# Eight-layer kernel: the last layer's queries prepared one tile at a time, its first tile's row maxima taken as one early block, and the shared-key layer's keys split before its queries

**Profiler page.** How to read it: one execution, slowest core, us unless ns; L and a number is a source line. 1 busy time by engine, 2 the same in 40 slices (tenths; PEclk the granted TensorE clock), 3 DMA queues, 4 the chain that set the end, 5 groups by cost and what they waited for, 6 DMA issues and landing times.

```text
span 748.0 us, 10710 instructions; the slowest of 8 cores (741.6 to 748.0 us)
## 1 busy us (share of the span) xinstructions
PE 639.4 (85%) x4010; PEld 379.8 (51%) x4010; DVE 403.7 (54%) x845; ACT 282.3 (38%) x457; POOL 140.6 (19%) x233
## 2 busy tenths in 40 slices
PE   7999986769999999769988779998975999844988
PEld 5346865324444478633444448644863244431567
DVE  2675435659888443448872622481324787444412
ACT  2732121136677831212766132045200277520620
POOL 3605011212461101021130311020001112140100
PEclk9989987669999999955999779979986599976999
DMA  8840005420100000642117005000404000234000
GB/s 242 215 129 1 0 13 63 59 27 2 61 4 2 3 0 1 77 70 25 58 32 86 1 2 71 14 3 5 61 0 62 3 2 2 34 50 45 3 1 14
DMA packets 27635, 28.83 MB, mean 39 GB/s; under 512 B 8264, under 2 KB 24136, under 8 KB 26944
## 3 DMA queue, kind: packets, MB, share of 16 engines
q1 hardware_dynamic: 26512, 25.66, 19.5%
q0 software_dynamic: 1072, 2.49, 2.1%
HBM read 13.64 MB, written 0.26 MB: 19 GB/s over the span
## 4 chain that ended last, share of the span: by engine, by line
PE 69%; DVE 16%; DMA 5%; ACT 4%; issue 3%; SPq 1%; POOL 1%; DVEq 0%; ACTq 0%
PE pv L901 10%; PE score L877 10%; PE row L701 9%; PE row L826 8%; PE score L701 8%; PE score L961 6%; DVE peaks L1284 6%; PE row L979 6%; DMA stacks<-part 2%; PE row L708 2%; DMA stacks<-peak_part 2%; PE row L912 2%; PE score L966 1%; DVE exact L1398 1%; SPq L682 1%
## 5 line engine op out<-in xcount | busy, mean ns | idle before, releaser
L1284 DVE TENSOR_REDUCE peaks<-row 128x1 f32<-128x512 f32 (+3 forms) x352 | 199.2, 616 | 54.8 <-PE row L826 32.5
L1525 ACT ACTIVATE probs<-score 128x1024 f32<-128x1024 f32 (+1 forms) x168 | 165.1, 984 | 88.9 <-PE score L877 62.9
L826 PE MATMUL row<-stacks 96*128 96x512 bf16 (+3 forms) x352 | 123.1, 416 | 31.0 <-DMA stacks<-part 21.6
L877 PE MATMUL score<-stacks 99*128 99x256 bf16 (+1 forms) x672 | 110.4, 280 | 10.0 <-DMA stacks<-peak_part 9.5
L901 PE MATMUL pv<-probs,values 128*17 128x256 f32 (+1 forms) x1344 | 103.5, 381 | 6.0 <-ACT oT L1546 4.1
L877 PEld LDWEIGHTS score<-stacks 99*128 99x128 bf16 x672 | 59.8, 101 | 64.8 <-issue 46.4
L826 PEld LDWEIGHTS row<-stacks 96*128 96x128 bf16 x352 | 36.3, 105 | 71.7 <-DVE peaks L1284 39.6
L701 PE MATMUL score<-nT,wide 128*128 128x256 f32 x240 | 60.8, 400 | 4.6 <-DVE exact L1189 3.0
L1677 POOL TENSOR_TENSOR peak_rest<-peak_rest,peak_part 8x128 f32<-8x128 f32 x44 | 18.4, 418 | 244.9 <-ACT peak_rest L1538 244.8
L1341 DVE SCALAR_TENSOR_TENSOR silu_g<-silu_g,score 128x512 f32<-128x512 f32 x28 | 19.2, 687 | 74.9 <-ACT silu_g L1562 37.5
L701 PEld LDWEIGHTS score<-nT,wide 128*128 128x128 f32 x240 | 47.2, 201 | 14.6 <-issue 8.1
(11 more groups left out here) (186 smaller groups left out, 770.6 us busy)
## 6 DMA issues: line engine op xcount, KB each, us to landing
stacks<-part SPq DMA_DIRECT2D x81, 128.0 KB
stacks<-peak_part SPq DMA_DIRECT2D x132, 2.0 KB
stacks<-in_ff_ug SPq DMA_DIRECT2D x1, 2048.0 KB, 15.7
stacks<-part POOLq DMA_DIRECT2D x15, 128.0 KB, 4.7
stacks<-in_ff_down SPq DMA_DIRECT2D x1, 1024.0 KB, 9.9
wide<-in_mod_in SPq DMA_DIRECT2D x1, 1024.0 KB, 8.7
wide<-in_mod_up SPq DMA_DIRECT2D x1, 1024.0 KB, 11.5
wide<-in_mod_down SPq DMA_DIRECT2D x1, 1024.0 KB, 13.9
```

Of the source, the lines that this page charges most:

```text
L826: last = nc.tensor.matmul(b.t[:, 0:keys - k0], queries(l, s, g)[0:STACK, h, t * P:t * P + P], keys_of(l)[0:STACK, head_of_keys(kind, h), k ...
L877: last = nc.tensor.matmul(bt[:, c, q0:], keys_of(l)[0:STACK + 3, head_of_keys(kind, h), kt * P:kt * P + P], queries(l, s, g)[0:STACK + 3, ...
L1284: ins = nc.vector.tensor_reduce(peaks[:, m // 4 % 2, h % 4, t:t + 1], b.t[:, 0:keys], AX.X, ALU.max, negate=True)
L1525: nc.scalar.activation(probs[:, n % 2, :, q0:], b.t[:, :, :].rearrange("p a (b t) -> p (a b) t", b=2)[:, :, q0:], ACT.Exp, scale=(8.0 if M ...
```

**Timings so far.**

- time, median of 3 executions: 748.37 us (748.07 to 749.91)
- profiled execution: its time, its span: 749.79 us, 748.0 us (slowest core)
- PE / DVE / ACT / POOL busy: 85% / 54% / 38% / 19%
- chain that ended last: PE 69%, DVE 16%, DMA 5%, ACT 4%
- 570 to 580 us (front of layer 6 ends): PE busy 2.00 us, DVE 6.02 us, DMA 98 GB/s
- 580 to 590 us: PE busy 8.54 us, DVE 8.48 us, granted clock 0.50
- 670 to 680 us (front of layer 7 ends): PE busy 0.00 us, DVE 0.69 us, DMA 118 GB/s
- 690 to 700 us: PE busy 9.51 us, DVE 8.18 us, granted clock 1.00

**Task.**

```python
# layer 6: all heads share one key and one value head
qkv = x @ w_attn
q = qkv[..., :H * hd].reshape(B, T, H, hd).transpose(0, 2, 1, 3)
k = qkv[..., H * hd:(H + 1) * hd].reshape(B, T, 1, hd).transpose(0, 2, 1, 3)
v = qkv[..., (H + 1) * hd:].reshape(B, T, 1, hd).transpose(0, 2, 1, 3)
...
q = q * cos + _rotate_half(q) * sin
k = k * cos + _rotate_half(k) * sin
scores = jnp.matmul(q, jnp.swapaxes(k, -1, -2)) * hd ** (-0.5)
attn = jax.nn.softmax(scores, axis=-1)
out = jnp.matmul(attn, v)
return out.transpose(0, 2, 1, 3).reshape(B, T, E) @ w_out

# layer 7: causal attention, then a gated MLP that it modulates
x = _rmsnorm(hidden_states, ln1_w)
scores = jnp.einsum('bqhd,bkhd->bhqk', q, k) / np.sqrt(HD).astype(np.float32)
scores = jnp.where(causal, scores, jnp.finfo(scores.dtype).min)
probs = jax.nn.softmax(scores, axis=-1)
attn = jnp.einsum('bhqk,bkhd->bqhd', probs, v).reshape(b, s, d) @ Wo.T
mod = MOD_SCALE * jnp.tanh(attn @ A)
...
return residual + mlp_out
```

**Change tried.** Three things change. In layer 7 each half's own query tile is transposed, projected (128 columns), split and stacked with its half, where both tiles were done together (256 columns) with the second half; the query stack of layer 7 is laid out by tiles. All 16 heads of layer 7's tile 0, which needs only the first half's keys, have their maxima taken as an early block, which is transposed and sent as one block of 16 heads (`first_peaks`, three DMAs); the ahead stages and the steps of layer 7 handle tile 1 alone, and its groups of four heads send tile 1's rows. In layer 6 the stages of the keys (projection, rest, second, parted) all come before those of the queries, and 8 heads are early instead of 4.

```diff
-SPLIT = {4: 8, 6: 4}
+SPLIT = {4: 8, 6: 8, 7: HEADS}
...
-        parts = [(l, s, "k")] + [(l, 0, "q")] * (s == HALVES - 1)
-        stages = [("nT_own",)] * (s == HALVES - 1)
-    for name in ("projection", "rest", "second", "parted"):
-        stages += [(name, *p) for p in parts]
+        stages = [("nT_own", s)]
+    names = ("projection", "rest", "second", "parted")
+    if kind == "shared":
+        stages += [(name, *p) for p in parts for name in names]
+    else:
+        stages += [(name, *p) for name in names for p in parts]
...
+def own_first(m):
+
+    return split(m) and ORDER[m][0] == LAST
+
+
+def row_tiles(m):
+
+    return range(1, HT) if own_first(m) else range(HT)
+
+
+def early_tiles(m):
+
+    return range(1) if own_first(m) else range(HT)
...
+            if g == len(SPANS) - 1:
+                plan.append(("first_peaks",))
...
+        q_last = q_flat[0][:, 0:2048].bitcast(BF16).rearrange("p (t h q) -> p t h q", t=HT, h=HEADS)
...
+        peaks_last = sb("peaks_last", [P, HEADS])
+        rest_last = sb("rest_last", [HEADS, P])
+        part_last = sb("part_last", [HEADS, 3, P], BF16)
...
+        def query(m, rows, t):
+
+            l, s, g, h = ORDER[m]
+            if l == LAST:
+                return q_last[0:rows, t, h, :]
+            return queries(l, s, g)[0:rows, h, t * P:t * P + P]
...
+        def peak_row(q, r):
+
+            l, s, g, j = QUAD_LIST[q]
+            row = slice(STACK + r, STACK + r + 1)
+            if l == LAST:
+                return q_last[row, HT - 1, 4 * j:4 * j + 4, :]
+            return queries(l, s, g)[row, 4 * j:4 * j + 4, :]
...
+            if l == LAST and what == "q":
+                return DK * P
...
+                def nT_own_(s):
+                    b = ring("nT_own", s)
                     b.wait_free(pe)
-                    pe.wait_ge(*own_ready.at(HALVES - 1))
-                    to_channels(b, nrm_own, 0).then_inc(*b.fill("nT_own", "act"))
+                    pe.wait_ge(*own_ready.at(s))
+                    for c in range(DK):
+                        last = nc.tensor.transpose(b.t[:, c * P:c * P + P], nrm_own[:, s, c * P:c * P + P], ident[:, :])
+                    last.then_inc(*b.fill(("nT_own", s), "act"))
...
-                    src, cols = (nT_own, slice(0, H)) if own else (nT, tokens(s))
+                    src, cols = (nT_own, slice(s * P, s * P + P)) if own else (nT, tokens(s))
...
+                    if l == LAST and t == HT - 1 and h == 0:
+                        wait_stacked(pe, l, 1, "k")
+                        wait_stacked(pe, l, 1, "q")
                     b = ring("rows", m, t)
-                    k0, keys = H if split(m) else 0, last_key(l, s, t)
+                    k0, keys = H if split(m) and l != LAST else 0, last_key(l, s, t)
...
+                    for t in early_tiles(m):
                         b = ring("early", m, t)
                         b.wait_free(pe)
-                        nc.tensor.matmul(b.t[:, 0:H], queries(l, s, g)[0:STACK, h, t * P:t * P + P],
-                                         keys_of(l)[0:STACK, head_of_keys(MIXED[l], h), 0:H], start=True, stop=True)\
-                            .then_inc(*b.fill(("early", m, t), "dve"))
+                        last = nc.tensor.matmul(b.t[:, 0:H], query(m, STACK, t),
+                                                keys_of(l)[0:STACK, head_of_keys(MIXED[l], h), 0:H], start=True, stop=l != LAST)
+                        if l == LAST:
+                            last = nc.tensor.matmul(b.t[:, 0:H], ident_b[:, :], own_mask[:, 0, :, :].rearrange("p u k -> p (u k)"),
+                                                    start=False, stop=True)
+                        last.then_inc(*b.fill(("early", m, t), "dve"))
...
+                def first_peaks():
+                    b, m = ring("first_peaks"), FIRST[LAST, 0, 0] + HEADS - 1
+                    b.wait_free(pe)
+                    pe.wait_ge(*ring("early", m, 0).dve.at(("early", m, 0)))
+                    nc.tensor.transpose(b.t[0:HEADS, 0:P], peaks_last[:, :], ident[:, :]).then_inc(*b.fill("first_peaks", "act"))
...
+                            pe.wait_ge(*last_in.at("rows"))
...
+                            dst, src = dst.rearrange("p (t q) -> p t q", q=P), q_last[0:STACK + 3, q0 // P:, h, :]
...
-                            row_scores(m, 0)
-                            row_scores(m, 1)
+                            for t in row_tiles(m):
+                                row_scores(m, t)
...
+                    ins = nc.vector.tensor_reduce(peak_of(m, t), b.t[:, 0:keys], AX.X, ALU.max, negate=True)
+                    if l == LAST or not (split(m) and h % 4 == 3 and t == HT - 1):
...
+                        nc.vector.tensor_reduce(early_of(m, t), b.t[:, 0:H], AX.X, ALU.max, negate=True)\
...
+                def first_peaks_out():
+                    b = ring("first_peaks")
+                    act.wait_ge(*b.filled.at("first_peaks"))
+                    nc.scalar.activation(part_last[:, 0, :], b.t[0:HEADS, 0:P], ACT.Copy)
+                    nc.scalar.activation(rest_last[:, :], b.t[0:HEADS, 0:P], ACT.Copy).then_inc(*b.act.next("first_peaks"))
...
+                def own_out(s):
+                    b = ring("nT_own", s)
+                    act.wait_ge(*b.filled.at(("nT_own", s)))
+                    nc.scalar.activation(nT_own[:, :, s * P:s * P + P], b.t[:, 0:DK * P].rearrange("p (c t) -> p c t", c=DK),
+                                         ACT.Copy).then_inc(*b.act.next(("nT_own", s)))
...
+                    if name == "first_peaks":
+                        pool.wait_ge(*ring("first_peaks").act.at("first_peaks"))
+                        m, p = rest_last[:, :], part_last[:, :, :]
+                        alone(pool_link, "last", nc.gpsimd.tensor_tensor, m, m, p[:, 0, :], ALU.subtract)
+                        alone(pool_link, "last", nc.gpsimd.tensor_copy, p[:, 1, :], m)
+                        alone(last_parts, "parts", nc.gpsimd.tensor_tensor, p[:, 2, :], m, p[:, 1, :], ALU.subtract)
...
+                        sp.wait_ge(*last_parts.at("parts"))
+                        for r in range(3):
+                            sp.dma_start(q_last[STACK + r:STACK + r + 1, 0, :, :], part_last[:, r, :]).then_inc(*last_in.next("rows", 16))
```

More of the change, by code:

```diff
@@ L348, in make_ring @@
         if m is not None:
-            for t in range(HT):
+            for t in row_tiles(m):
                 take(("rows", m, t), at + t, at + t)
         if name == "early":
-            for t in range(HT):
+            for t in early_tiles(*args):
                 take(("early", *args, t), at + t, at + t)
@@ L356, in make_ring @@
             take((name, *args), at + 2, 10 * PLAN.index(("rest", *args)))
-        if name in ("nT", "hT", "c", "values", "out", "rank", "nT_own", "fold_down", "wo_a"):
+        if name in ("nT", "hT", "c", "values", "out", "rank", "nT_own", "fold_down", "wo_a", "first_peaks"):
             take((name, *args), at + 2, at + 2)
@@ L512, in build @@
         peaks = sb("peaks", [P, 2, 4, HT])
-        early_peaks = sb("early_peaks", [P, max(SPLIT.values()), HT])
+        early_peaks = sb("early_peaks", [P, max(n for l, n in SPLIT.items() if l != LAST), HT])
+        peaks_last = sb("peaks_last", [P, HEADS])
+        rest_last = sb("rest_last", [HEADS, P])
+        part_last = sb("part_last", [HEADS, 3, P], BF16)
         peak_rest = sb("peak_rest", [4 * HT, 2, P])
@@ L574, in build @@
         own_ready = signal("own_ready")
+        last_parts = signal("last_parts")
+        last_in = signal("last_in")
         first_part = signal("first_part")
@@ L629, in queries, with quad_peaks, peak_of, early_of @@
             return q_pairs[s][:, HEADS * g:HEADS * g + HEADS, :] if MIXED[l] == "local" else q_alone[s]
+        def query(m, rows, t):
[3 more added lines that the diff above has]
+            return queries(l, s, g)[0:rows, h, t * P:t * P + P]
+        def quad_peaks(q):
+            v = peaks[:, q % 2, :, :].rearrange("p h t -> p (h t)")
+            return v[:, 0:4] if QUAD_LIST[q][0] == LAST else v
+        def peak_of(m, t):
+            if ORDER[m][0] == LAST:
+                return quad_peaks(m // 4)[:, m % 4:m % 4 + 1]
+            return peaks[:, m // 4 % 2, m % 4, t:t + 1]
+        def early_of(m, t):
+            n = m - span(m)[0]
+            return peaks_last[:, n:n + 1] if ORDER[m][0] == LAST else early_peaks[:, n, t:t + 1]
+        def quad_rows(q):
+            return slice(0, 4 if QUAD_LIST[q][0] == LAST else 4 * HT)
+        def peak_row(q, r):
[4 more added lines that the diff above has]
+            return queries(l, s, g)[row, 4 * j:4 * j + 4, :]
         def values_at(l):
@@ L678, in stack @@
                     dst = q_pairs[s][rows, :, :]
+                elif l == LAST:
+                    dst = q_last[rows, s, :, :]
                 else:
@@ L721, in nT_ @@
                     to_channels(b, nrm, HT * s).then_inc(*b.fill(("nT", l, s), "act"))
```

(66 more changed lines are left out.)

**Predicted.** The prediction took a chain to bound the kernel: all engines wait for the last stack transfers, then VectorE's maxima. Layer 7's 6.5 us and layer 6's 3 us made 9.5, kept as 8.5: 740 us, range 735.5 to 744.5.

**After the run.** Faster: a run takes 0.74% less time than it did.

Against the kernel before, the changed kernel's time has the ratio 0.9926, 95% interval 0.9903 to 0.9948: 748.37 us become 742.8 us, 5.5 us less (3.9 to 7.3). In a second comparison, on another chip, the ratio was 0.9905 (0.9864 to 0.9946). The profiled execution took 742.8 us with a span of 741.0 us on its slowest core, core 0; PE was busy for 87% of it, DVE for 55%. In some executions the cores of one die run at a lower granted clock and the time is some per cent longer; times and ratios here leave those out.

What follows compares the result with a forecast made beforehand.

Steps and rivals of the forecast that it cites:

- stretch of low clock: Both layers: scores move to where the granted clock was still 0.50, so 8.5 us of the 9.5 us sum is kept.
- Shorter query transfers: Layer 7, second half's stack: six of twelve transfers halved give 3.3 us, shorter transposes and projections ahead another 0.5 us.
- Only the second tile in the stages ahead: Layer 7, first row to first scores: maxima need 7 us instead of 10.96, but peak rows limit the gain to 3 us.
- Steps without the first tile: Layer 7, behind the first scores: five steps without tile 0 save about 1 us.
- Extra work of the first half: Layer 7: the first half's added query work costs about 1 us ahead of the second half.
- the reordered keys: Layer 6: key transfers leave earlier and unload the final burst by up to 1.5 us, taken as 1 us.
- the four added early heads: Layer 6: eight maxima fall from 0.63 to 0.34 us, the added eight fit in 4.98 us idle: 2 us.
- the reading of the wait: Before the first rows: all engines wait for the last stack transfers of a layer's second half; layer 6 idles 4.98 us.

**Why the forecast held in sum, and where its steps were wrong.**

The forecast was 740 us, 8.5 us less (6.5 from the last layer and 3 from layer 6, less 1 for a stretch of low clock), in a range of 735.5 to 744.5 us. The terms given for the last layer add up to 6.8 us, not 6.5. The time came out at 742.8 us, a ratio of 0.9926 (0.9903 to 0.9948) to the kernel before.

**The main cause.** The last layer's first scores start 5.6 us sooner behind its second half's normalisation (31.5 us instead of 37.1, medians of eight cores): 3.2 us because the second half's stacks land sooner, and 2.4 us because behind the landing only the second tile's maxima are left, while the first tile's 16 run in the wait for it. That part of the change alone gave a ratio of 0.9928 (0.9885 to 0.9971). Made to wait for the second half's stacks, the same 16 maxima took 6.4 us of VectorE after the landing and put the first scores back by 6.6 us; the ratio to the kernel before was then 0.9965 (0.9928 to 1.0001), whose interval still overlaps that of the whole change. Layer 6's part alone gave 0.9954 (0.9930 to 0.9978).

**Shorter query transfers: right in size.** Six of twelve 128 KB transfers halved and shorter projections ahead were put at 3.3 and 0.5 us, together 3.8. Normalisation to first row went from 26.0 to 22.8 us, 3.2 us. With the early block made to wait, so that nothing but the transfers could hold the first row matmul, the stack landed 22.1 to 22.7 us behind the normalisation: the gain belongs to the transfers and the shorter work ahead of them, which no run separates, and not to the block.

**Only the second tile in the stages ahead: right, and limited as foretold.** The forecast let the DMA of the peak rows (the row maxima sent into the query stack) cap the gain at 3 us. First row to first scores went from 11.17 to 8.74 us, 2.4 us, and the wait that ended last ahead of the scores was the DMA of the peak rows: at 683.04 us, 3.0 us behind their first issue at 680.05.

**Steps without the first tile: right.** The five steps that no longer carry the first tile were put at about 1 us. Where the clock was not below 1.00 behind the last layer's first scores, its attention took 25.2 us before and 24.1 us after.

**Extra work of the first half: too dear.** Put at 1 us, it cost 0.4 us (6.3 to 6.65 us between the last heads turned and the normalisation).

**Layer 6: the sum was near, both of its terms wrong.** The forecast gave the reordered keys 1 us and the four added early heads 2 us. In the changed kernel layer 6's first scores start 3.7 us sooner (29.4 to 25.7 us behind the key rotation, VectorE's first instruction on the second half's keys). But with the keys first and the early heads left at four they started 4.5 us sooner (24.9 us). So the reordering gave 4.5 us, and the added early heads took 0.8 us away; what they would have given with the wait still there, no run shows. The step that failed is the reading of the wait. It was taken as one burst of key and query transfers of the second half that must all land. The layer's first rows need the second half's keys, but only the first half's queries. In the kernel before, the stages of keys and queries alternated, so the key's third part, a transfer of 64 KB, was made late and issued as the sixth of seven on SyncE's queue, 12.3 us behind the key rotation (562.25) and behind five query transfers of 128 KB. The timeline and then the chain of waits of that kernel have it; in the chain a DMA's time runs from its issue to its landing:

```profile
571.46 4.33 SPq L682 DMA_DIRECT2D stacks<-part  x7
```

```profile
573.93 0.59 SPq L682
574.57 6.31 DMA stacks<-part
580.97 0.38 PE row L826
```

It took 6.31 us to land. Key transfers of that size on GpSimd's queue took 2.4 us ahead of this burst, and 4.6 us in it (the DMA issues of GpSimd from 563 to 570 us, then from 572.4 to 574 us):

```profile
stacks<-part POOLq DMA_DIRECT2D x3, 64.0 KB, 2.4
stacks<-part POOLq DMA_DIRECT2D x2, 64.0 KB, 4.6
```

The Trainium skill, "DMA: Bandwidth & Descriptors", section "Queues, rings and completion order", says that each DMA engine consumes the descriptors of one queue's ring in their order. The trace agrees with that rule, as the key's transfer landed only when the burst was nearly over (574.57 + 6.31 = 580.88), but does not single it out: the 4.6 us on the other queue show that sharing the engines with the burst delays a transfer too. With the keys first it was issued at 563.97 us, 3.1 us behind the key rotation and ahead of all query transfers, and the waits of TensorE hold no DMA any more between 560 and 588 us. Changed kernel, waits of TensorE (us in total, times, longest):

```profile
PE row L914 <- ACT values L1595: 3.2, 1, 3.2
PE score L764 <- DVE exact L1270: 1.5, 1, 1.5
PE row L914 <- DVE early_peaks L1378: 0.7, 1, 0.7
```

With the wait gone there was no idle time left for early heads. Each added head costs two maxima of 0.34 us early and saves only the difference between 0.63 and 0.34 us, twice, later: four heads cost 8 x 0.34 = 2.7 us and save 8 x 0.29 = 2.3 us, and one more joining instruction of 0.17 us comes on top. That is a loss of 0.6 us by this count. Measured, the first row came 2.7 us later and the way from it to the first scores was 1.9 us shorter: 0.8 us.

**What the earlier starts gave back.** On the median cores the stretches sum to 8.5 us. Part of each earlier start falls into a time when TensorE still runs at its low level. Layer 6's attention behind its first scores grew from 57.0 to 58.5 us. On the slowest core its first steps cost this, scores, row maxima's matmuls and value product making one step (chain of waits, changed kernel; the clock was 0.50 in the first three lines and 1.00 in the last three):

```profile
586.81 0.85 PE score L958 x4
587.66 0.85 PE row L894 x2
...
590.22 0.99 PE pv L982 x8
...
594.01 0.54 PE score L958 x4
594.56 0.43 PE row L894 x2
594.99 0.56 PE pv L982 x8
```

A step takes 2.69 us at 0.50 and 1.53 us at 1.00, so a microsecond of steps moved into the slow stretch gives back 0.43 us. The cores bear this price out. Behind layer 6's first scores the clock was at 0.50 for 2.2 to 5.6 us in the kernel before and for 3.5 to 7.2 us in the changed one. If 0.43 us is taken off for each of these microseconds, the attention is 55.9 to 56.0 us long on all 16 cores traced without the last layer's part of the change (the kernel before, and layer 6's part alone), and 55.4 to 55.5 us on all 48 traced with it. So on the median core 2.0 us were given back here, and 0.5 us came from the last layer's part; why that part shortens layer 6's steps is not shown.

The last layer shows the same on some cores only. Its first scores to its end took 24.1 to 24.6 us on six cores of the changed kernel, 25.8 on one and 27.0 on the slowest, where the clock was still low. Windows of the slowest core, and then of core 3:

```profile
675.00:680.00 5.00, 4.76 (x17) 1.96 (x16) 4.34 (x7) 0.42 (x2) 1.09 (x3) 0.50 0.01 2
680.00:685.00 5.00, 4.40 (x19) 2.05 (x18) 2.85 (x5) 0.89 (x3) 1.14 (x4) 0.50 0.02 4
685.00:690.00 5.00, 5.00 (x38) 2.52 (x36) 1.73 (x3) 2.61 (x5) 0.96 (x3) 0.57 0.00 0
```

```profile
675.00:680.00 5.00, 3.85 (x17) 1.47 (x16) 4.32 (x7) 0.69 (x4) 1.11 (x3) 0.78 0.00 0
680.00:685.00 5.00, 3.98 (x42) 2.40 (x41) 2.67 (x4) 2.70 (x6) 1.16 (x4) 1.00 0.02 4
```

On the slowest core 6.6 us of it ran at 0.50, worth 2.8 us at the same price. In the kernel before, the clock was back at 1.00 ahead of the last layer's first scores on every core, and this stretch took 25.2 to 25.6 us on all. The forecast allowed 1 us for the low clock, which was too little; the profile shows 2.0 us in layer 6 and up to 2.9 us more on a core of the last layer, and the metric is the slowest core. That this is all of the 3 us between the forecast and the first measurement is argued, not shown: the measured intervals are 3 us wide and more, a second comparison, on another chip, gave 0.9905, which is 7.1 us of 748.37, and adding matmuls to keep TensorE busy in the last layer's wait only moved the slow stretch onto the scores. That the sum came out near is in part luck: layer 6's reordering gave more than forecast, and its added early heads and the low clock took more.

**What to carry to other kernels.**

Before filling a wait, name the very transfer that ends it and what the next instruction needs; a small transfer that is made late and queued behind large ones that nobody waits for yet is better moved ahead of them than its wait is filled (here 4.5 us), and once it is moved the filling may cost more than it gives (here 0.8 us). Work moved into a true wait is worth its full length up to the next limit, here 6.6 us for 16 maxima. Count how much of an earlier start falls into a stretch of low granted clock, and read it on all cores, since the slowest one sets the time.

**What the runs showed of the hardware.**

The stretch at the low clock level around layer 6's maxima did not keep its length: it lasted some 20 us on seven cores of the changed kernel and 17 on the eighth, and 17 on all eight with four early heads, and the attention behind the first scores was 58.0 to 58.6, 56.9 and 57.3 us long. How much of a stretch ran at 0.50 accounted for its length to about 0.1 us in layer 6, at 0.43 us for each microsecond, on 64 cores of eight traces. Matmuls added to a wait of the last layer moved its slow stretch later and did not shorten the time behind the first scores. A granted clock of 0.81 showed late in the kernel on two to six cores of five of the eight traces, with and without added matmuls.
